# Cross attention of a decoder layer with one head on each half of TensorE's rows, and its projections kept in SBUF

**Profile.** One profiled execution on the slowest core, in us unless ns is written; L12 is line 12 of the kernel. 1 busy time (PEld: TensorE's weight loads), 2 busy tenths in 40 slices (PEclk: granted clock), 3 DMA queues, 4 the chain that ended last, 5 costly groups with the idle time before them and its releaser, 6 DMA issues. The chain is left out here.

```text
span 1487.3 us, 24352 instructions
## 1 busy us (share of the span) xinstructions
PE 1192.5 (80%) x9298; PEld 590.0 (40%) x9298; DVE 1011.8 (68%) x2048; ACT 729.4 (49%) x1466; POOL 513.6 (35%) x273
## 2 busy tenths in 40 slices
PE   5777899899898769689998989999998992475542
PEld 3422333333332357344444444444444431362332
DVE  6689788788784175567575757565756513987966
ACT  3146677777777622124444444444444552236664
POOL 8000000000000031046767676767676893610001
PEclk9779999999999976799999999999999996597877
DMA  3800020020000230520404040403122004500001
GB/s 103 183 23 1 2 47 2 2 47 2 1 2 1 90 152 17 151 56 14 122 13 122 13 122 14 111 24 91 44 73 62 2 23 137 195 1 1 1 0 57
DMA packets 36378, 78.86 MB, mean 53 GB/s; under 512 B 6241, under 2 KB 16514, under 8 KB 35878
## 3 DMA queue, kind: packets, MB, share of 16 engines
q1 hardware_dynamic: 36070, 77.03, 18.8%
q0 software_dynamic: 192, 0.27, 0.2%
HBM read 49.09 MB, written 28.18 MB: 52 GB/s over the span
## 5 line engine op out<-in xcount | busy, mean ns | idle before, releaser
L1111 POOL TENSOR_TENSOR total<-total,xprobs 128x1410 f32<-128x1410 f32 (+12 forms) x160 | 397.4, 2483 | 235.7 <-ACT xprobs L1159 231.0
L1159 ACT ACTIVATE xprobs<-psum 128x193 f32<-128x193 f32 (+5 forms) x560 | 222.6, 428 | 337.4 <-PE psum L1313 188.2
L494 ACT ACTIVATE probs<-psum 128x512 f32<-128x512 f32 (+3 forms) x640 | 296.8, 537 | 148.9 <-PE psum L610 83.6
L513 DVE TENSOR_REDUCE mx<-psum 128x2 f32<-128x1024 f32 (+3 forms) x320 | 324.0, 1060 | 55.8 <-PE psum L556 31.4
L1199 DVE CUSTOM_DVE_ANT_0 xjunk<-psum,contraction_rows 128x512 f16<-128x512 f32 (+3 forms) x448 | 239.4, 584 | 86.1 <-PE psum L1263 48.7
L1290 PE MATMUL psum<-xprobs,v_st 128*64 128x193 f32 (+5 forms) x1120 | 180.9, 438 | 7.6 <-ACT xprobs L1159 7.2
L605 PE MATMUL psum<-contraction_rows 64*128 64x512 f16 (+3 forms) x640 | 171.2, 355 | 17.3 <-ACT probs L494 13.4
L1258 PE MATMUL psum<-KHL,QHH 128*128 128x512 f16 (+3 forms) x448 | 146.5, 347 | 27.3 <-DMA KM<-xdense_qk 17.0
L556 PE MATMUL psum<-contraction_rows 64*128 64x512 f16 (+3 forms) x640 | 145.1, 365 | 27.9 <-DVE mx L513 24.1
L1308 PE MATMUL psum<-QHH,KHL 128*128 128x193 f16 (+5 forms) x560 | 164.9, 300 | 3.1 <-ACT xprobs L1159 2.4
L1309 PE MATMUL psum<-contraction_rows,KM 128*128 128x193 f16 (+5 forms) x560 | 163.7, 297 | 0.0
(11 more groups left out here) (183 smaller groups left out, 1687.2 us busy)
## 6 DMA issues: line engine op xcount, KB each, us to landing
xdense_qk<-xdense SPq DMA_DIRECT2D x32, 400.2 KB, 4.1
QHH<-xdense_qk SPq DMA_DIRECT2D x16, 400.2 KB, 7.1
KHL<-xdense_qk SPq DMA_DIRECT2D x16, 400.2 KB, 7.1
contraction_rows<-dense_qk SPq DMA_DIRECT2D x48, 128.0 KB
at<-att_x SPq DMA_DIRECT2D x3, 2048.0 KB, 8.7
att_x<-att SPq DMA_DIRECT2D x8, 448.0 KB, 2.5
contraction_rows<-xdense_qk SPq DMA_DIRECT2D x8, 400.2 KB, 10.3
KM<-xdense_qk SPq DMA_DIRECT2D x8, 400.2 KB, 11.5
```

Source lines behind the costliest of these rows:

```text
L494: nc.scalar.activation(probs[:, i % SETS, j, q0:], s_ps(n)[:, q0:], ACT.Exp, scale=1.0 / SELF_ONE).then_inc(exp_done, 1)
L513: nc.vector.tensor_reduce(mx[c][:, j:j + 2, t, i], pair(n)[:, :, 0:keys], AX, ALU.max).then_inc(aux_used, 1)
L1111: nc.gpsimd.tensor_tensor(total[0:rows, c, :, q0:n], total[0:rows, c, :, q0:n], probs[0:rows, i % SETS, :, q0:n], ALU.add).then_inc(sum_do ...
L1159: nc.scalar.activation(probs[0:rows, i % SETS, h, lo:hi], s_ps(n)[0:rows, 0:hi - lo], ACT.Exp, scale=1.0 / XONE).then_inc(exp_done, 1)
```

**Starting point.**

| what | value |
|---|---|
| median of 3 executions | 1490.33 us (1489.69 to 1504.53) |
| the profiled execution | 1489.14 us, its span 1487.3 us |
| TensorE matmuls busy, whole span | 1192.5 us (80%) |
| VectorE, ScalarE, GpSimd busy, whole span | 1011.8, 729.4, 513.6 us |
| 820 to 1100 us of the span (280 us, steady cross attention): TensorE, VectorE, ScalarE, GpSimd busy | 263.6, 188.3, 120.8, 188.3 us |
| granted TensorE clock there | 1.00 |
| DMA share there | 0.22 |
| idle before the maxima's matmul (L1258), whole span | 27.3 us, 17.0 of it ended by the read-back of KM |

**Computes.**

```python
q = heads(x @ Wq) * 64 ** -0.5              # 16 heads of 64
k, v = split(heads(ctx @ Wkv))
dots = q @ k.T                              # causal from below, padded keys masked
dots = where(mask, dots, -max); dots = where(triu(k=m - n + 1), -max, dots)
out = softmax(dots) @ v
x = layernorm(x + out @ Wo + bo)
```

**Modification.** Each of a pair's two heads sits on its own half of the partitions (64 rows), as the projection leaves it, so nothing is laid out anew: QK holds q_hi, q_lo, k_hi, k_lo of three pairs of heads in SBUF, and the DRAM round trip is gone. A score tile of both heads is now four 64-row matmuls per head, in turn on the two halves: k_hi q_hi, k_hi q_lo, k_lo q_hi, and [ones; mask row] with [shift; BIG]. The maxima are one 64-row matmul per head, both heads after each other, and take two auxiliary banks. The triangle is added in two 64-row matmuls per head, 64 and 128 wide. The slots of the plan are pairs of tiles: TensorE waits for the banks of both before it starts either.

```diff
-        for h in range(2):
-            for i, (k0, keys) in enumerate(pieces(min(P * t + P, SX))):
-                out.append(("max", p, c, t, h, k0, keys, i))
+        for i, (k0, keys) in enumerate(pieces(min(P * t + P, SX))):
+            out.append(("max", p, c, t, k0, keys, i))
...
-                tiles += [((p, c, kt, h, lo, hi), hi - lo + OVERHEAD) for h in range(2) for lo, hi in segments]
+                tiles += [((p, c, kt, lo, hi), 2 * (hi - lo + OVERHEAD)) for lo, hi in segments]
...
-    return tiles, interleave(tiles, items)
+    head, after, tail, _ = interleave(tiles, items)
+
+
+    banks, at = {}, 0
+    for group in (head, *(after[key] for key, _ in tiles), tail):
+        for _, it in group:
+            banks[it] = at
+            at += 2 if it[0] == "max" else 1
+    placed = lambda group: [(banks[it], it) for _, it in group]
+    return tiles, (placed(head), {key: placed(x) for key, x in after.items()}, placed(tail), banks)
 
 
 def attend_cross(nc, d, m):
 
-    tiles, (head, after, tail, number) = cross_plan()
-    items = head + [x for key, _ in tiles for x in after[key]] + tail
+    pairs, (head, after, tail, number) = cross_plan()
+    items = head + [x for key, _ in pairs for x in after[key]] + tail
+
+
+    tiles = [(p, c, kt, h, lo, hi) for (p, c, kt, lo, hi), _ in pairs for h in range(2)]
...
-                def projections_out(p):
-                    sp.wait_ge(aux_used, number["k", p, np_ - 1] + 1)
-                    for part in range(4):
-                        sp.dma_start(d.xdense[p % 2, part], dense[:, part, 0:SX]).then_inc(dense_out, 16)
-
-                def lay_out(p):
-
-                    sp.wait_ge(dense_out, 64 * (p + 1))
-                    if p >= 2:
-                        sp.wait_ge(s_ready, tiles_until[sets_until(p - 2, 1) - 1])
-                    if p:
-                        sp.wait_ge(rows_in, 96 * p)
-                    for tile, half, part in ((m.QHH, 0, 0), (m.KHL, 0, 2), (m.KHL, 1, 3), (m.QHH, 1, 0),
-                                             (m.QL, 0, 1), (m.KM, 0, 2)):
-                        sp.dma_start(tile[XD * half:XD * half + XD, p % 2, :, 0:SX],
-                                     d.xdense[p % 2, part].rearrange("(h d) q -> d h q", h=2)).then_inc(rows_in, 16)
-
                 def shift_row(p, c):
                     q0, n = XQS[c]
                     rows = d.xshift_T[c][0:2 * XNT[c], :]
                     sp.wait_ge(aux_used, number["shift", p, c] + 1)
                     sp.dma_start(rows, shift_T[c][:, :]).then_inc(shift_out, 16)
                     sp.wait_ge(shift_out, 16 * (2 * p + c + 1))
-                    sp.dma_start(m.QL[XD:XD + 1, p % 2, :, q0:q0 + n],
-                                 rows.rearrange("(o h t) q -> o h (t q)", o=1, h=2)[:, :, 0:n]).then_inc(shift_in, 16)
-                    sp.wait_ge(shift_in, 16 * (2 * p + c + 1))
+                    for h in range(2):
+                        sp.dma_start(m.QR[XD * h:XD * h + 1, p % 2, q0:q0 + n],
+                                     rows.rearrange("(h t) q -> h (t q)", h=2)[h:h + 1, 0:n]).then_inc(shift_in, 16)
+                    sp.wait_ge(shift_in, 32 * (2 * p + c + 1))
...
-                    nc.scalar.activation(dense[:, i, q0:q0 + w], aux(n)[:, 0:w], ACT.Copy).then_inc(hi_done, 1)
+                    nc.scalar.activation(m.QK[:, it[1] % 3, i, q0:q0 + w], aux(n)[:, 0:w], ACT.Copy).then_inc(hi_done, 1)
...
-                        _, _, c, t, h, k0, keys, i = it
+                        _, _, c, t, k0, keys, i = it
                         rows = key_rows(t)
-                        nc.vector.tensor_tensor_reduce(
-                            out=junk[0:rows, n % RING, 0:keys], in0=bank[0:rows, 0:keys],
-                            in1=m.key_add[0:rows, k0:k0 + keys], scale=1.0, scalar=-3.0e38, op0=ALU.add,
-                            op1=ALU.max, accum_out=mx[c][0:rows, h, t - XC0 * c, i:i + 1]).then_inc(aux_used, 1)
+                        for h in range(2):
+                            if h:
+                                dve.wait_ge(aux_ready, n + 2)
+                            nc.vector.tensor_tensor_reduce(
+                                out=junk[0:rows, (n + h) % RING, 0:keys], in0=aux(n + h)[0:rows, 0:keys],
+                                in1=m.key_add[0:rows, k0:k0 + keys], scale=1.0, scalar=-3.0e38, op0=ALU.add,
+                                op1=ALU.max, accum_out=mx[c][0:rows, h, t - XC0 * c, i:i + 1]).then_inc(aux_used, 1)
...
-                    side = p % 2
-                    if n >= RING:
-                        pe.wait_ge(aux_used, n - RING + 1)
+                    QK = m.QK[:, p % 3]
+                    last_bank = n + 1 if it[0] == "max" else n
+                    if last_bank >= RING:
+                        pe.wait_ge(aux_used, last_bank - RING + 1)
...
-                        _, _, c, t, h, k0, keys, i = it
-                        if (c, t, h, i) == (0, 0, 0, 0):
-                            pe.wait_ge(rows_in, 96 * (p + 1))
+                        _, _, c, t, k0, keys, i = it
+                        if (c, t, i) == (0, 0, 0):
+                            pe.wait_ge(aux_used, number["k", p, np_ - 1] + 1)
                         rows = key_rows(t)
-                        last = nc.tensor.matmul(bank[0:rows, 0:keys], m.QHH[:, side, h, P * t:P * t + rows],
-                                                m.KHL[:, side, h, k0:k0 + keys], start=True, stop=True)
-                        if k0 + keys == min(P * t + P, SX):
-
+                        diagonal = k0 + keys == min(P * t + P, SX)
+                        for h in range(2):
+                            half = slice(XD * h, XD * h + XD)
+                            last = nc.tensor.matmul(aux(n + h)[0:rows, 0:keys], QK[half, 0, P * t:P * t + rows],
+                                                    QK[half, 2, k0:k0 + keys], start=True, stop=True)
+                            if not diagonal:
+                                last.then_inc(aux_ready, 1)
+                        if diagonal:
                             at = P * t - k0
-                            last = nc.tensor.matmul(bank[0:rows, at:at + rows], m.big_ident[:, 0:rows], m.tri_qk[:, 0:rows],
-                                                    start=False, stop=True, skip_group_check=True)
+                            for j, cut in enumerate((0, HALF)):
+                                for h in range(2):
+                                    half = slice(XD * h, XD * h + XD)
+                                    last = nc.tensor.matmul(aux(n + h)[0:rows, at + cut:at + rows], big_half[half, j, 0:rows],
+                                                            half_qk[half, j, cut:rows], start=False, stop=True,
+                                                            skip_group_check=True)
+                                    if j:
+                                        last.then_inc(aux_ready, 1)
+                        return
...
-                for n, (key, _) in enumerate(tiles):
-                    p, c, kt, h, lo, hi = key
-                    par, qa, rows = p % 2, XQS[c][0], key_rows(kt)
+                for number_of_pair, (key, _) in enumerate(pairs):
+                    p, c, kt, lo, hi = key
+                    n, QK = 2 * number_of_pair, m.QK[:, p % 3]
+                    qa, rows = XQS[c][0], key_rows(kt)
                     q0 = max(0, P * kt - qa)
                     keys, cols = slice(P * kt, P * kt + rows), slice(qa + lo, qa + hi)
-                    out = s_ps(n)[0:rows, 0:hi - lo]
+                    diagonal = P * kt >= qa and lo == q0
                     if kt == 0:
-                        pe.wait_ge(shift_in, 16 * (2 * p + c + 1))
-                    if n >= SRING:
-                        pe.wait_ge(exp_done, n - SRING + 1)
-                    nc.tensor.matmul(out, m.KHL[:, par, h, keys], m.QHH[:, par, h, cols], start=True, stop=True)
-                    last = nc.tensor.matmul(out, m.KM[:, par, h, keys], m.QL[:, par, h, cols], start=False, stop=True,
-                                            skip_group_check=True)
-                    if P * kt >= qa and lo == q0:
-
-                        last = nc.tensor.matmul(out[:, 0:rows], m.big_ident[:, 0:rows], m.tri_kq[:, 0:rows],
-                                                start=False, stop=True, skip_group_check=True)
-                    last.then_inc(s_ready, 1)
+                        pe.wait_ge(shift_in, 32 * (2 * p + c + 1))
+                    if n + 1 >= SRING:
+                        pe.wait_ge(exp_done, n + 1 - SRING + 1)
+                    sides = [(QK[:, 2, keys], QK[:, 0, cols]), (QK[:, 2, keys], QK[:, 1, cols]),
+                             (QK[:, 3, keys], QK[:, 0, cols]), (m.KR[:, keys], m.QR[:, p % 2, cols])]
+                    for i, (k_side, q_side) in enumerate(sides):
+                        for h in range(2):
```

(104 more changed lines are left out.)

**Estimate beforehand.** TensorE was taken to set the pace, busy 94% at full clock, so its columns and waits count. Savings of 40 + 5 + 12 us less 30 back gave about 27 us, so 1463 us, range 1435 to 1494.

**Outcome.** Run time went up by 2.3%.

The changed kernel takes 1525.64 us (median; 1524.45 to 1534.12) beside 1490.01 us of the kernel before: a ratio of 1.0226, 95% interval 1.0178 to 1.0274. By the ratio it is slower by about 34 us (the medians differ by 36) where 27 us less were forecast.

A forecast was written before the change was run, and what follows sets the result against it.

The forecast's parts named there:

- 57 us saved: The forecast's savings on TensorE: 40 us from the maxima, 5 from narrower triangle matmuls, 12 from the round trip.
- two 64-row matmuls on opposite row halves overlap: In self attention: two of 512 columns end 0.42 us after the first began, where one alone takes 0.38.
- scores keep their cost: Score matmuls change little: four times 512 columns per head pair before, some 0.21 us each; four pairs of that width after.
- maxima halve: Maxima matmuls on TensorE: 448 of them, some 0.18 us of streaming each, are 80 us, of which 40 fall away.
- the wait for the projections' round trip falls away: TensorE waited 17 us in all for the DRAM round trip; 12 us taken as won.
- Pairs of score tiles in three banks: Next pair needs the exponential of the previous pair's first head: 0.25 us uncovered on average at 120 places, 30 us lost.
- Pairs of maxima in three auxiliary banks: A pair takes two of three auxiliary banks; VectorE will hold TensorE now and then; nothing in the sum.
- its worst case: Score coupling uncovered at all 120 places (72 us, not 30) and VectorE's holds costing 5 more: slower, at 1510 us.

**Why the forecast was wrong.**

The forecast was 27 us less, of 57 us saved and 30 us given back; the changed kernel takes about 34 us more, a miss of 61 us. Two holds for which the sum had nothing measure 27 and 32 us when each is taken away alone: the ring of three auxiliary banks, which maxima, projections and sums share, and the making of the shifts, the scaled maxima that each pair's scores wait for.

**What was removed was seen rightly.** The forecast said that two 64-row matmuls on opposite row halves overlap, that scores keep their cost, that maxima halve, and that the wait for the projections' round trip falls away. In the changed kernel three pairs of 512 columns take 0.82 us where one matmul takes 0.38, a pair of maxima takes 0.38 us, and the 17.0 us of waiting for the transfer are gone; the stage's first shifts are copied 13 us earlier. How much TensorE time that saved in all was not measured by itself. An estimate: with the three holds below taken away one at a time, the gains are 2.17%, 1.56% and 1.83% of 1490 us, 83 us together; taken from the changed kernel's 1523.7 us (1.0226 x 1490) they leave 1441 us, near the 1433 that the forecast's savings alone (57 us) make. It takes the three gains to add, which no run shows for the two rings together.

**The main cause of the slowdown: with the heads in pairs TensorE waits at three places where it hardly waited, or waited less, before, and taking each of the three away alone won 23 to 32 us.** With the shifts put right and one of the two rings given a fourth bank, the kernel was 1.8% (score ring) and 2.1% (auxiliary ring) faster than the kernel before; these two kernels leave out the cross attention's result, as the bank is taken from it.

- *Pairs of score tiles in three banks.* The forecast had this: the next pair needs the exponential of the previous pair's first head, 0.25 us at 120 places, 30 us. The trace shows 100 waits, 38.6 us where the kernel before has 2.4; 75 of them stand behind a pair of 193 columns, of which there are 96. A fourth score bank took them to 2.6 us and the kernel by 23 us (ratio 1.0226 to 1.0070). The mechanism holds, and the size is within 9 us by either measure.
- *Pairs of maxima in three auxiliary banks.* This step failed: the forecast said that VectorE would hold TensorE "now and then", put nothing for it in the sum and 5 us in its worst case. A pair takes two of three banks, so TensorE can fill the next only when VectorE is done with the first bank of the last pair, or with the output or projection that lies in it. TensorE waited 39.4 us for maxima (2.0 before) and 10.4 us for the attention's output (1.7 before). A fourth auxiliary bank took the idle time ahead of the maxima's matmuls from 50.5 to 25.9 us and the kernel by 27 us (1.0226 to 1.0043). That VectorE was busy only 67% of the stretch said nothing about this: in the changed kernel's steady part the waits for maxima stand at four places of each head pair, 0.6 to 1.5 us each.
- *The shifts.* This step is missing from the forecast altogether, and taking it away won the most. VectorE scales the maxima with an instruction from SBUF to SBUF that did not end while GpSimd added: it ended within 0.04 us of the add in each of the six cases, 3.04 us for 14 numbers a partition. The changed plan puts it 0.15 us behind the start of the add, where the kernel before had it 2.18 us in and paid 1.04 us. TensorE's next instruction needs the result, where in the kernel before a weighing came first; so it stood 3.42 us, and the clock of the 5.5 us behind such a wait was 0.50 in two cases and 0.69 in four. Scaled on the way out of PSUM instead, behind the transposition, the instruction takes 0.28 us during the add, the waits for the shifts fall from 23.8 to 4.4 us, the clock stays at 1.00 and the kernel is 32 us faster (1.0226 to 1.0009). Part of the 32 was there before: the kernel before waited 12.3 us for its shifts, and was not tried with this edit, so how much of the slowdown is the shifts' is not shown.

The Trainium skill, "SBUF — State Buffer", section "Who interferes with whom", says that a tensor_scalar in a two-port mode and a GpSimd instruction exclude each other for a whole instruction, and that "Whoever issues first gets the shared pair for the whole instruction". This case's trace agrees: 827.51 + 3.04 us is 830.55, 827.36 + 3.16 us is 830.52, the form that reads PSUM was not held, and a scaling that began 0.03 us ahead of the add took 0.17 us. Which mode the instruction ran in, no trace here shows.

**The rival reading, that TensorE's order alone was to blame, holds in part.** With the transposition of the shifts moved behind a fill of v, one of k and a sum, VectorE's instruction still took 3.07 us, but TensorE worked meanwhile and its waits for the shift fell from 23.8 to 3.3 us. The kernel won only some 14 us instead of 32, because the moved item takes one of the three auxiliary banks at its new place: 14.7 us of waits for projections appeared at the following maxima, up to 2.91 us each (the waits there rose by 7 us in all), and the clock stayed at 0.96. So the hold costs only where TensorE has nothing ahead of the result, and a new order has its own price in the ring.

**What stays open.** How the 32 us of the shifts divide was not measured. An estimate from the trace: 19 us of waits went, and some 25 us of TensorE at half clock behind the six waits (worked out from the 0.50 and 0.69 above) are worth up to 12 us. The kernel without any of the three holds did not run, because PSUM has no room for both larger rings beside the weighted values, and the weighted values in one bank with both rings at three banks did not run by itself.

**What to carry to other kernels.**

When work is issued in pairs, count the banks that a pair needs beside those in the ring: three banks of single tiles are two tiles ahead, three banks of pairs are half a pair ahead. Price this by the chain from the last matmul of a pair to the release of its first bank, for every ring that the pairs go through, and do not let a mean busy share of 67% stand for a ring's slack. When a change moves the phase of one engine against another, look in the trace before for short instructions whose length varies (here 0.17 to 2.29 us for 12 or 14 numbers): they are held by something, and a new phase can make the hold longer. Where an item is moved out of the way of such a hold, count again the banks that it takes at its new place.

**What was not expected of the hardware.**

A VectorE instruction that takes 0.17 us elsewhere lasted 3.04 us when it began 0.15 us after a GpSimd instruction on other data; the end of the one is the end of the other within 0.04 us, six times. A reduction from SBUF to SBUF wholly inside such an add took 0.21 us as ever. After one such wait of 3.42 us TensorE's clock was at the lower level (0.50, 1.2 GHz) for 5.5 us, and eight float32 matmuls took 2.57 us instead of 1.41.
